# Two fused layers: B and C spread over the channels by DMA, delta refilled in two transfers, softplus in three pieces, the two gates side by side

## The diff under test

B and C go to a DRAM scratch of their own (`keep_bc`) and come back by transfers that repeat each row to 8 partitions (`spread_b`, four of 256 KB in group 6; `spread_c`, one of 1 MB in group 5). The eight matmuls and evictions are gone. The refill of delta is split: quads 1 to 3 are fetched once their three decays of the group before are made, quad 0 by itself after the fourth. Softplus stands in three pieces in groups 2 and 3, with its Ln in place; the two Gelu gates stand in neighbouring slots at the start of group 4 with no decay between them; `inner` moves from group 1 to group 0, and VectorE's softplus steps from group 5 to 4.

```diff
         scr = nc.dram_tensor("scr", (2, 2, HALVES, 32, QUADS, WIDE), F32, kind="Internal").ap()
+
+        scr_bc = nc.dram_tensor("scr_bc", (2, 32, QUADS, WIDE), F32, kind="Internal").ap()
         outv = out.rearrange("b (c p) h w -> b p c (h w)", p=P)
 
-        LEAD, PER = 18, 19
+        LEAD, PER = 10, 11
         DSTEPS = 5
         NORM_AT = [0, CC + 9, 2 * CC + 18]
...
 
-            def keep(n, src, buf):
-
-                for q in range(QUADS):
+            def keep(n, src, buf, quads=range(QUADS)):
+
+                for q in quads:
                     sp.dma_start(scr[n, buf, :, :, q, :].rearrange("h d c -> d h c"),
                                  src[32 * q:32 * q + 32, buf, :, :]).then_inc(scr_in, 16)
 
-            def spread(n, dst, buf, gi, landed):
-
-                rows = scr[n, buf, gi // GPH, D8 * (gi % GPH):D8 * (gi % GPH) + D8, :, :].rearrange("d q c -> d (q c)")
-                sp.dma_start(dst[:].rearrange("p q c -> p (q c)"),
-                             rows.unsqueeze(0).broadcast_to((P // D8, D8, BLKS * WIDE))).then_inc(landed, 16)
+            def spread(n, dst, buf, gi, first, end, landed):
+
+                rows = scr[n, buf, gi // GPH, D8 * (gi % GPH):D8 * (gi % GPH) + D8, first:end, :]
+                sp.dma_start(dst[:, first:end, :].rearrange("p q c -> p (q c)"),
+                             rows.rearrange("d q c -> d (q c)").unsqueeze(0).broadcast_to(
+                                 (P // D8, D8, (end - first) * WIDE))).then_inc(landed, 16)
 
             def spread_delta(buf, gi):
-                spread(0, delta_s, buf, gi, delta_in)
+                spread(0, delta_s, buf, gi, 1, BLKS, delta_in)
+
+            def spread_delta0(buf, gi):
+                spread(0, delta_s, buf, gi, 0, 1, delta0_in)
+
+            def keep_bc(buf):
+                for q in range(QUADS):
+                    sp.dma_start(scr_bc[buf, :, q, :], bc[32 * q:32 * q + 32, :]).then_inc(bc_kept, 16)
+
+            def spread_b(buf, q):
+
+                sp.dma_start(brep[:, q, :], scr_bc[buf, 0:P // D8, q, :].unsqueeze(1).broadcast_to(
+                    (P // D8, D8, WIDE))).then_inc(b_in, 16)
+
+            def spread_c(buf):
+                rows = scr_bc[buf, P // D8:2 * P // D8, :, :].rearrange("n q c -> n (q c)")
+                sp.dma_start(crep[:, buf, :, :].rearrange("p q c -> p (q c)"),
+                             rows.unsqueeze(1).broadcast_to((P // D8, D8, BLKS * WIDE))).then_inc(c_in, 16)
 
             def spread_du(buf, gi):
-                spread(1, du_s, buf, gi, du_in)
+                spread(1, du_s, buf, gi, 0, BLKS, du_in)
 
             def lead(T):
...
+                sp.wait_ge(misc_free, T.at(PER, 7))
+                keep_bc(0)
                 sp.wait_ge(scr_in, T.at(128, 128))
                 spread_delta(0, 0)
+                spread_delta0(0, 0)
                 spread_du(0, 0)
+                sp.wait_ge(bc_kept, T.at(64, 64))
+                for q in range(QUADS):
+                    spread_b(0, q)
+                spread_c(0)
                 sp.wait_ge(g_done, T.at(BLKS * GROUPS, BLKS))
                 spread_du(0, 1)
+                sp.wait_ge(exp_done, T.at(BLKS * GROUPS, 3))
+                spread_delta(0, 1)
 
             def tile_steps(T, t, image):
                 nb = 1 - T.buf
...
                     if gi < 7 or not T.last:
 
                         sp.wait_ge(exp_done, T.at(BLKS * GROUPS, BLKS * gi + BLKS))
-                        spread_delta(*((T.buf, gi + 1) if gi < 7 else (nb, 0)))
-                    if gi == 6 and not T.last:
+                        if gi == 6 and not T.last:
+                            keep(1, du, nb, range(QUADS - 1, QUADS))
+                            sp.wait_ge(scr_in, T.at(128, 256))
+                        spread_delta0(*((T.buf, gi + 1) if gi < 7 else (nb, 0)))
+                    if gi < 6 or not T.last:
+                        to = (T.buf, gi + 2) if gi < 6 else (nb, gi - 6)
+                        if gi == 6:
+
+                            for q in range(QUADS):
+                                sp.wait_ge(g_done, T.at(BLKS * GROUPS, BLKS * 7 + q + 1))
+                                spread_b(nb, q)
+
+                        sp.wait_ge(g_done, T.at(BLKS * GROUPS, BLKS * gi + 2 * BLKS))
+                        spread_du(*to)
+                        sp.wait_ge(exp_done, T.at(BLKS * GROUPS, BLKS * gi + BLKS + 3))
+                        spread_delta(*to)
+                    if gi == 4 and not T.last:
+                        sp.wait_ge(misc_free, T.at(PER, LEAD + 7))
+                        keep_bc(nb)
+                    if gi == 5 and not T.last:
                         sp.wait_ge(delta_ok, T.at(1, 2))
                         keep(0, delta, nb)
-                    if gi < 6 or not T.last:
-
-                        sp.wait_ge(g_done, T.at(BLKS * GROUPS, BLKS * gi + 2 * BLKS))
-                        if gi == 6:
-                            keep(1, du, nb)
-                            sp.wait_ge(scr_in, T.at(128, 256))
-                        spread_du(*((T.buf, gi + 2) if gi < 6 else (nb, gi - 6)))
+                        sp.wait_ge(bc_kept, T.at(64, 128))
+                        keep(1, du, nb, range(QUADS - 1))
+                        sp.wait_ge(w_ready, T.at(BLKS * GROUPS, 0))
+                        spread_c(nb)
 
             def one_image(image, nxt):
...
                     pool.wait_ge(chain, T.at(CPER * GROUPS, CPER * more + BOTH[q]))
                 else:
@@ -417,11 +463,11 @@
                 nc.gpsimd.tensor_tensor(S[:, gi % 2, q, :], S[:, gi % 2, q, :], crep[:, buf, q, :],
                                         ALU.mult).then_inc(w_ready, 1)
 
-            def products(T, gi, more, b_free):
+            def products(T, gi, more):
                 pool.wait_ge(du_in, T.at(16 * GROUPS, 16 * more + 16))
+                if gi == 0:
+                    pool.wait_ge(b_in, T.at(64, 64 + 8 * more))
                 for q in range(BLKS):
-                    if b_free is not None:
-                        pool.wait_ge(misc_free, T.at(PER, b_free + q))
                     nc.gpsimd.tensor_tensor(g[:, gi % 2, q, :], du_s[:, q, :], brep[:, q, :],
                                             ALU.mult).then_inc(g_done, 1)
 
...
-            def repeat(T, wt, q):
-                misc(T)
-                mm(p_misc[:], wt[QS[q], :], bc[QS[q], :], start=True, stop=True).then_inc(misc_full, 1)
 
...
-                if (gi, slot) == (1, 2) and not T.first:
+                if (gi, slot) == (1, 3) and not T.first:
                     outputs(T)
                 if T.last:
                     return
-                if (gi, slot) == (1, 1):
+                if (gi, slot) == (0, 3):
 
                     pe.wait_ge(x_in[nb], T.at(8, 16 if nb else 24))
-                    inner(T, nb, 0)
-                if (gi, slot) == (1, 3):
-                    inner(T, nb, 1)
+                if (gi, slot) in ((0, 3), (0, 4)):
+                    inner(T, nb, slot - 3)
                 if (gi, slot) == (2, 1):
                     step_sizes(T, nb)
-                if (gi, slot) in ((2, 2), (3, 1)):
-                    step_sizes_out(T, gi - 2)
-                if (gi, slot) == (3, 2):
+                if (gi, slot) in ((2, 2), (2, 3)):
+                    step_sizes_out(T, slot - 2)
+                if (gi, slot) == (3, 1):
                     b_and_c(T, nb)
-                if (gi, slot) in ((4, 2), (4, 3)):
-
-                    gates(T, nb, slot - 2)
+                if (gi, slot) in ((4, 1), (4, 2)):
+
+                    gates(T, nb, slot - 1)
                 if (gi, slot) == (4, 4):
                     c_and_b(T, nb)
-                if (gi, slot) == (5, 1):
+                if (gi, slot) == (5, 3):
                     sum_states(T)
-                if gi == 6 and slot > 0:
-                    repeat(T, copy_b, slot - 1)
-                if gi == 7 and slot > 0:
-                    repeat(T, copy_c, slot - 1)
-
             def tile_steps(T, t):
                 b, nb = T.buf, 1 - T.buf
...
-            def softplus(T, buf, more):
-
-
-                act.wait_ge(misc_free, T.at(PER, T.misc + 1))
-                fn(sp_e[:], sp_e[:], ACT.Exp, scale=-1.0).then_inc(soft_act, 1)
-                act.wait_ge(soft_act, T.at(5, 5 * more + 1))
-                fn(sp_u[:], sp_e[:], ACT.Relu, bias=logc[:, 0:1]).then_inc(soft_act, 1)
-                act.wait_ge(soft_act, T.at(5, 5 * more + 2))
-                fn(du[:, buf, :, :], sp_u[:], ACT.Ln, bias=logc[:, 1:2]).then_inc(soft_act, 1)
-                act.wait_ge(soft_act, T.at(5, 5 * more + 3))
-                fn(sp_u[:], sp_e[:], ACT.Relu, scale=-1.0, bias=logc[:, 4:5]).then_inc(soft_act, 1)
-                act.wait_ge(soft_act, T.at(5, 5 * more + 4))
-                fn(sp_u[:], sp_u[:], ACT.Square, scale=-0.5, bias=logc[:, 5:6]).then_inc(soft_act, 1)
+            def softplus(T, buf, more, part):
+                def after(n):
```

(97 more changed lines are left out.)

## The computation

```python
xz = xf @ W_in                       # xf: (pixels, 8 tokens, 32)
xp, z = xz[..., :64], xz[..., 64:]
xs = concatenate([xp, xp[:, ::-1]], axis=0)
x_dbl = xs @ W_x                     # 2 + 16 + 16 columns
dts, Bs, Cs = x_dbl[..., :2], x_dbl[..., 2:18], x_dbl[..., 18:]
delta = softplus(dts @ W_dt + b_dt + b_dt)          # 64 channels
for each token t:
    h = exp(delta[t, :, None] * A) * h + (delta[t] * xs[t])[:, None] * Bs[t][None, :]   # 64 x 16 states
    y[t] = sum over the 16 states of h * Cs[t]
y = (y_forward + y_backward[::-1] + skip terms) * gelu(z)
out = x + groupnorm(y @ W_out)
```

## Where the time went without the edit

| | |
|---|---|
| median of three runs | 10141.71 us |
| profiled execution: own time / span | 10129.52 us / 10127.7 us |
| VectorE busy | 7614.1 us (75%) |
| TensorE matmul busy | 6371.9 us (63%) |
| GpSimd busy | 5230.0 us (52%) |
| ScalarE busy | 3382.0 us (33%) |
| DMA moved | 1213.70 MB, 120 GB/s over the span |
| DMA, 1024 KB from scratch (delta, du) | 1024 transfers, median 7.1 us from issue to landing |
| DMA, 128 KB to scratch | 512 transfers, median 2.5 us |
| matmul for B / for C (`copy_b`, `copy_c`) | 512 / 512, mean 1135 / 1136 ns |
| eviction of these (L831) | 512, mean 595 ns |
| decays (L846) | 2048, mean 684 ns |

### Profiler output for the unedited kernel

How to read it: one execution, slowest core, us unless ns; L and a number is a source line. 1 busy time by engine, 2 the same in 40 slices (tenths; PEclk the granted TensorE clock), 3 DMA queues, 4 the chain that set the end, 5 groups by cost and what they waited for, 6 DMA issues and landing times. The chain is left out here.

```text
span 10127.7 us, 74745 instructions
## 1 busy us (share of the span) xinstructions
PE 6371.9 (63%) x13744; PEld 2064.5 (20%) x13744; DVE 7614.1 (75%) x11580; ACT 3382.0 (33%) x4767; POOL 5230.0 (52%) x4102
## 2 busy tenths in 40 slices
PE   4555555699555555569955555556995555555699
PEld 1111111244111111124411111112441111111244
DVE  6888888843688888884268888888427888888842
ACT  3333333212433343321243334332124333433212
POOL 5777777300577777720057777772005777777200
PEclk6656665799665656589965665658996555556899
DMA  5667766300567676620056776662006666666200
GB/s 139 156 160 164 162 158 159 83 8 15 135 156 165 161 162 155 164 75 8 15 139 157 163 163 160 157 163 71 8 15 143 160 162 163 158 160 160 65 8 17
DMA packets 221289, 1213.70 MB, mean 120 GB/s; under 512 B 27680, under 2 KB 46504, under 8 KB 87848
## 3 DMA queue, kind: packets, MB, share of 16 engines
q1 hardware_dynamic: 220968, 1210.64, 50.5%
HBM read 1126.65 MB, written 83.89 MB: 120 GB/s over the span
## 5 line engine op out<-in xcount | busy, mean ns | idle before, releaser
L425 POOL TENSOR_TENSOR arena<-arena 128x512 f32<-128x512 f32 x2048 | 2680.2, 1340 | 2928.2 <-DMA arena<-scr 2915.6
L417 POOL TENSOR_TENSOR arena<-arena 128x512 f32<-128x512 f32 x2048 | 2567.4, 1268 | 1281.8 <-DVE arena L1172 620.3
L846 ACT ACTIVATE p_six<-arena,a_neg 128x512 f32<-128x512 f32 x2048 | 1351.9, 684 | 2455.9 <-DMA arena<-scr 889.9
L510 PE MATMUL p_y<-arena,gather 128*32 128x512 f32 x4096 | 870.9, 938 | 1318.2 <-POOL arena L417 1318.2
L492 PE MATMUL p_misc<-arena,copy_b 32*128 32x512 f32 x512 | 529.4, 1135 | 822.1 <-DVE arena L1160 691.0
L1190 DVE TENSOR_TENSOR p_six<-p_six,arena 128x512 f32<-128x512 f32 x512 | 355.8, 695 | 812.3 <-ACT p_six L846 711.1
L492 PE MATMUL p_misc<-arena,copy_c 32*128 32x512 f32 x512 | 529.8, 1136 | 247.4 <-ACT arena L831 247.4
L507 PE MATMUL p_y<-arena,skip 128*128 128x512 f32 x256 | 242.3, 1049 | 615.2 <-POOL arena L417 615.2
L1413 DVE TENSOR_TENSOR arena<-arena,img 128x512 f32<-128x512 f32 x64 | 44.1, 692 | 735.8 <-ACT arena L1001 735.8
L831 ACT ACTIVATE arena<-p_misc 128x512 f32<-128x512 f32 x512 | 304.4, 595 | 833.6 <-PE p_misc L492 644.9
L687 PE MATMUL p_six<-arena,wx 128*128 (+1 forms) x1152 | 500.9, 592 | 3.4 <-ACT arena L975 2.6
(11 more groups left out here) (161 smaller groups left out, 12405.2 us busy)
## 6 DMA issues: line engine op xcount, KB each, us to landing
arena<-scr SPq DMA_DIRECT2D x1024, 1024.0 KB, 7.1
scr<-arena SPq DMA_DIRECT2D x512, 128.0 KB, 2.5
xt<-in_x_pair SPq DMA_DIRECT2D x64, 256.0 KB, 7.0
arena<-in_x SPq DMA_DIRECT2D x4, 4096.0 KB, 12.6
out<-arena SPq DMA_DIRECT2D x32, 512.0 KB, 2.8
wx<-in_block SPq DMA_DIRECT2D x8, 1920.0 KB, 10.3
c_dsc<-in_dsc SPq DMA_DIRECT2D x1, 768.0 KB
wx<-in_block SPq DMA_DIRECT2D x4, 192.0 KB, 2.4
```

Source lines behind the costliest of these rows:

```text
L417: nc.gpsimd.tensor_tensor(S[:, gi % 2, q, :], S[:, gi % 2, q, :], crep[:, buf, q, :], ALU.mult).then_inc(w_ready, 1)
L425: nc.gpsimd.tensor_tensor(g[:, gi % 2, q, :], du_s[:, q, :], brep[:, q, :], ALU.mult).then_inc(g_done, 1)
L510: i = mm(p_y[QS[q], :], gather[:, gi % GPH, :], S[:, gi % 2, q, :], start=False, stop=gi % GPH == GPH - 1)
L846: fn(dec[:, q, :], delta_s[:, q, :], ACT.Exp, scale=a_neg[:, gi:gi + 1]).then_inc(exp_done, 1)
```

## On the chip

About level: a run takes 0.47% more time than it did.

The changed kernel takes 10189.26 us (median of five runs, 10168.12 to 10197.08) against 10133.52 us before on the same chip: ratio 1.0047, 95% interval 1.0033 to 1.0062. It is slower, by 56 us between the medians or 0.9 us in each of the 64 tiles, where 9710 us was forecast (the ratio is of the means of the five runs, the medians alone give 1.0055). The profiled execution's span is 10190.6 us.

The account below looks back on a forecast made before the run. VectorE's chain was taken to set the pace, with 10.9 us of stall in each of 64 tiles (at most 700 us to gain); about 11 - 4 = 7 us off a tile, 64 x 6.7 = 430 us, gave 9710 us, range 9560 to 9940.

Parts of the forecast that it names:

- VectorE's chain sets the pace, and 10.9 us of a tile's 112.8 are stall: First layer's 64 tiles: VectorE packed except waiting for ScalarE's decays at each group's first step; gain at most 700 us.
- ScalarE's stall of 4.58 us before group 5 goes: Group 5: softplus and two gates with table loads delay the decays; rearranging them was expected to remove VectorE's 4.58 us wait.
- the earlier refill of delta shortens the others: Other stalls: delta's refill starts only after the fourth decay (ScalarE waited 3.66 us); starting three quarters earlier should shorten these.
- The matmuls and evictions for B and C lie mostly off the path: The eight matmuls and evictions repeating B and C: mostly off the path; removing them keeps ScalarE's list free.
- With B and C by DMA 3 to 4 us of waits, new or remaining, are left in a tile: Tile's start: B's transfers stand just ahead of the next tile's first du and delta, expected to leave 3 to 4 us.
- 11 - 4 = 7: Per tile: about 11 us of stall less 4 us of waits; 64 x 6.7 = 430 us in all.
- 193 against 197 GB/s: DMA queues: 18.1 MB a tile plus 2.4 MB at 106 us is 193 GB/s; queues were 90% busy at 197.
- It would end slower if the transfers delayed the tile's start by 13 us in all: Groups around tile's start: B's and C's transfers delay du and delta 13 us, over the 10.9 winnable; 10270 us, chance 0.07.

## Review

### Why the prediction was wrong

The forecast was 9710 us; the kernel took 10189.26 us, 0.47% more than before by the ratio of the means.

The main cause lies in the list of SyncE, which issues all transfers in the order of its program. Each tile's delta and du are copied to DRAM scratch and read back from there, spread over the partitions. In each tile this list stands 9.5 us (114.2 us in 12 tiles; 1.7 us before) waiting for the copies of delta and du to scratch to land. C's megabyte ahead of the last copy makes about half of that: with C's transfer moved behind the next tile's first du and delta the wait was 5.0 us. Nothing else leaves during the wait, and then B's four transfers stand ahead of the next tile's first du and delta. These land so late that VectorE stands up to 10.0 us at the tile's start, where no single stall was over 4.6 us before. With the copies sent in group 4 and the wait for them behind B's transfers, same bytes, the kernel took 9853.65 us, 336 us less; with a sixteenth of B's and C's bytes and the wait in its place, then 5.1 us long, 9734.41 us, 455 us less; with both 9630.44 us.

Point by point:

- *VectorE's chain sets the pace, and 10.9 us of a tile's 112.8 are stall.* Right. The times follow the stall, taken over 1400 us: 13.5 us in a tile in the change, 7.5 us with the copies sent in group 4, 5.3 us with a sixteenth of B's and C's bytes and the wait in its place, 3.0 us with B and C by matmul.
- *ScalarE's stall of 4.58 us before group 5 goes, and the earlier refill of delta shortens the others.* Right, and worth more than the 290 us set down for the experiment: with B and C by matmul and all the rest of the change the kernel took 9639.49 us, 486 us or 7.6 us a tile below the 10125.94 us beside it. In the tile followed in the trace of the change VectorE has no break in front of group 5.
- *The matmuls and evictions for B and C lie mostly off the path.* Right as far as the runs show: without them, and with nearly no bytes in their place, the kernel took 9630.44 us; with them 9639.49 us, and the intervals of the ratios overlap (0.9487 to 0.9518, 0.9506 to 0.9538). No run shows a gain from taking them away. The two also differ in where the copies are sent; the matmul form with early copies was not run.
- *With B and C by DMA 3 to 4 us of waits, new or remaining, are left in a tile.* This is the step that failed, the term that was mis-sized: 12.8 us were left (eight whole tiles of the trace). Against the form with matmuls, in which 3.0 us remain, B and C by DMA cost (10189.26 - 9639.49) / 64 = 8.6 us of time in a tile. (The forecast's sum, 11 - 4 = 7, was carried on as 6.7 us; that moves it by 20 us at most.) The prediction named B's place ahead of du and delta, but weighed megabytes against the rate of the queues, 193 against 197 GB/s, and took the cost for one of load. The 197 GB/s were no ceiling: the queues moved 229 GB/s from 506 to 518 us. Load without the harmful wait costs 9853.65 - 9630.44 = 223 us or 3.5 us a tile; but it comes on top of what remains, and 7.5 us of stall were left in that kernel's tile, so even for load alone the term was too small by about half. What it left out is the list: that SyncE works through its list in order, that the wait for the copies stands in that list ahead of B, du and delta, and that C put in front of the last copy makes the wait longer. Moving this wait behind B's transfers took 266 us off, moving C's transfer 236 us.
- *It would end slower if the transfers delayed the tile's start by 13 us in all.* The losing side was named, but with a chance of 0.07. Its trigger was there to be read in the diff: the last copy of du comes right behind C's transfer, and the wait for it right in front of the spreads.

The two causes aren't a sum. The bytes cost 455 us with the wait in its place and 223 us without it; the late copies and their wait cost 336 us at full size and 104 us with a sixteenth of the bytes. Some 230 us belong to both: long transfers make the wait long, and the wait bunches them at the one place where the next tile needs its data.

The time grew by less than the stall suggests. In the traces of the two kernels 56 steps from tile to tile (14 in each image) take 6303.0 us before and 6381.4 us after, 78 us or 1.4 us each more, and all the rest of the execution 15 us less; where these 15 us come from was not followed.

### What to carry to other kernels

Before work is moved to DMA, read the issuing engine's list as one reads a compute engine's: for each wait in it, ask what stands behind it that doesn't need it, and what in front of it on the queue makes it longer. Here the data that is written out and read back was best sent as soon as it was there, with the wait for it right before the first reader: that was worth 336 us. A mean rate under the highest rate seen says little at a tile's boundary, where the queues were 87% busy for 12 us and the next tile's data came last. And matmuls on an engine with slack may be the cheaper copy: here 9639.49 us against 9853.65 us, the best that B and C by DMA reached at full size.

### What the runs showed of the hardware

In these kernels a transfer's time to landing follows its neighbours more than its size. In the change 768 KB of delta took 9.5 us (median) and 1024 KB of du 7.2 us. The larger one leaves first and the smaller one shares the queue with it; the smaller one is also made of shorter rows (6 KB and not 8 KB), and no run separates the two. The same 256 KB transfers of B took 4.5 us issued in a bunch after the wait, 8.5 us where they left earlier and met the rest of the traffic, and that second kernel was 336 us faster. The 128 KB copies to scratch took 2.5 us before, 6.8 us in the change and 6.2 us with B and C by matmul, so C's megabyte is not what slowed them most. The rows of the page of that kernel, with the copies to scratch sent in group 4:

```profile
arena<-scr SPq DMA_DIRECT2D x512, 768.0 KB, 9.4
...
arena<-scr_bc SPq DMA_DIRECT2D x256, 256.0 KB, 8.5
arena<-scr_bc SPq DMA_DIRECT2D x64, 1024.0 KB, 12.2
```

Here the longer times to landing of B and C were no loss, as these transfers started earlier.
